# Row maxima as bf16 pieces, alternating scores and normalisation moved to GpSimd, in an eight-core attention stack

**Trace summary.** The page is one execution under the profiler, slowest core; times in us unless marked ns, Lnnn a source line. Parts: engine busy times, 40 slices in busy tenths (PEclk is TensorE's granted clock), DMA queues, the critical chain, the costliest instruction groups (busy, mean ns, idle before and its releaser), DMA issues.

```text
span 262.6 us, 8027 instructions; the slowest of 8 cores (257.4 to 262.6 us)
## 1 busy us (share of the span) xinstructions
PE 238.5 (91%) x3364; PEld 168.1 (64%) x3364; DVE 165.1 (63%) x413; ACT 128.4 (49%) x249; POOL 116.0 (44%) x142
## 2 busy tenths in 40 slices
PE   6688999999998999999999999969979989788882
PEld 4435576767765667777687767757957766566431
DVE  4315488767799658885984662668467633955534
ACT  2444365756556245657545534445546714853051
POOL 6287687656777256887455311021273001620100
PEclk9999999999999579999999999997999999999997
DMA  6999600000000000000000000000000000000000
GB/s 125 335 331 355 220 4 4 4 2 2 2 2 2 2 1 2 2 2 4 2 2 2 4 2 2 2 0 2 0 1 4 4 0 2 0 2 0 0 2 20
DMA packets 1620, 9.59 MB, mean 37 GB/s; under 512 B 176, under 2 KB 560, under 8 KB 1072
## 3 DMA queue, kind: packets, MB, share of 16 engines
q1 hardware_dynamic: 1584, 9.08, 10.9%
HBM read 8.95 MB, written 0.13 MB: 35 GB/s over the span
## 4 chain that ended last, share of the span: by engine, by line
PE 74%; DVE 10%; issue 6%; ACT 4%; DMA 3%; POOL 1%; POOLq 0%; SPq 0%; DVEq 0%; ACTq 0%
PE psO L1662 12%; PE psT L1639 10%; PE psT L1627 8%; PE psS L1610 8%; PE psK L1585 4%; PE psV L1597 3%; DMA x<-x_tiles 3%; PE psK L1586 3%; PE psS L1034 2%; PE psK L1569 2%; PE psK L330 2%; PE psS L587 2%; PE psV L1681 2%; PE psQ L1708 1%; PE psK L572 1%
## 5 line engine op out<-in xcount | busy, mean ns | idle before, releaser
L1439 DVE TENSOR_REDUCE maxes<-psS 128x16 f32<-128x1024 f32 x32 | 39.1, 1221 | 20.1 <-PE psS L1610 20.0
L1840 POOL TENSOR_TENSOR kx<-kT,w_A 128x1024 f32<-128x1024 f32 x16 | 32.1, 2004 | 29.7 <-ACT kT L1767 29.7
L1610 PE MATMUL psS<-kx,qT 32*64 32x256 f32 x512 | 40.1, 432 | 0.8 <-DVE maxes L1439 0.8
L1627 PE MATMUL psT<-maxwide,maxpick 32*64 32x512 f32 x256 | 37.3, 653 | 1.6 <-DVE maxwide L1446 1.6
L1639 PE MATMUL psT<-qx,kT 32*64 32x256 f32 x512 | 34.8, 387 | 0.0
L1846 POOL TENSOR_TENSOR qx<-qT,w_A 128x1024 f32<-128x1024 f32 x16 | 30.3, 1895 | 6.3 <-PE psT L1639 5.4
L1775 ACT ACTIVATE shifted<-psT 128x1024 f32<-128x1024 f32 x16 | 16.4, 1024 | 31.0 <-PE psT L1639 31.0
L1639 PEld LDWEIGHTS psT<-qx,kT 32*64 32x64 f32 x512 | 20.1, 138 | 13.4 <-issue 8.5
L1775 ACT ACTIVATE probs<-psT 128x1024 f32<-128x1024 f32 x16 | 16.4, 1024 | 21.9 <-PE psT L1639 21.8
L1610 PEld LDWEIGHTS psS<-kx,qT 32*64 32x64 f32 x512 | 18.6, 146 | 7.5 <-issue 4.6
L1662 PEld LDWEIGHTS psO<-vbd,probs 128*64 128x64 f32 x512 | 17.0, 143 | 5.9 <-issue 5.9
(11 more groups left out here) (319 smaller groups left out, 474.0 us busy)
## 6 DMA issues: line engine op xcount, KB each, us to landing
w_D<-weights_D SPq DMA_DIRECT2D x1, 2608.0 KB, 27.1
w_F<-weights_F SPq DMA_DIRECT2D x1, 1536.0 KB, 12.3
w_C<-weights_C SPq DMA_DIRECT2D x1, 1256.0 KB, 18.4
context<-ctx_T SPq DMA_DIRECT2D x1, 1024.0 KB, 16.2
x<-x_tiles SPq DMA_DIRECT2D x1, 896.0 KB, 7.9
w_E<-weights_E SPq DMA_DIRECT2D x1, 637.5 KB, 28.0
w_A<-weights_A SPq DMA_DIRECT2D x1, 329.0 KB, 5.9
w_B<-weights_B SPq DMA_DIRECT2D x1, 321.5 KB, 12.9
```

The costliest lines, as they stand in the source:

```text
L1439: nc.vector.tensor_reduce(maxes[:, k % 2, 2 * half:2 * half + 2, 0:2 * HG], psSS[:, :].rearrange("p (g r m) -> p g r m", g=2, m=S), AX.X, ...
L1610: last = nc.tensor.matmul(psS[g % 2][o:o + 64, (b // 2) * 256:(b // 2) * 256 + 256], qT4[rows_of(g), k % 4, batch(b)], kx2[rows_of(g), k % ...
L1627: nc.tensor.matmul(psT[g % 2][64 * e:64 * e + 64, :], maxpick[rows_of(g), e, :], maxwide[rows_of(g), m % 2, :], start=True, stop=False)
L1840: nc.gpsimd.tensor_tensor(kx2[:, k % 2, :, :], bc(kT4[:, k % 4, :], 1, HG), bc(w("headmask"), 2, TOK), ALU.mult).then_inc(t.kx.sem, 1)
```

**Timings so far.**

| | before |
|---|---|
| profiled execution, its span | 262.6 us (slowest of 8 cores, 257.4 to 262.6) |
| time of the three runs | 266.13 us (265.52 to 266.92) |
| TensorE busy | 238.5 us, 91% |
| VectorE busy | 165.1 us, 63% |
| ScalarE busy | 128.4 us, 49% |
| GpSimd busy | 116.0 us, 44% |
| chain that ended last | TensorE 74%, VectorE 10%, issue 6%, ScalarE 4% |
| 130 to 140 us: busy PE, DVE, ACT, POOL of 10 us | 10.00, 7.59, 4.94, 6.06 |
| 80 to 90 us, the same | 8.37, 8.44, 3.53, 5.59, granted clock 0.77 |
| 90 to 100 us, the same | 10.00, 5.63, 4.27, 4.70, granted clock 0.72 |
| POOL `kx`, `qx`, 128x1024 | 16 of 2004 ns, 16 of 1895 ns |
| POOL `in_rstd`, `in_negmean`, `in_shift`, 128x2 | 16 each, 698, 195, 194 ns |
| ACT `xn`, 128x128 (apply) | 32 of 483 ns |
| DVE `maxwide`, 128x512 | 16 of 688 ns |
| DVE `in_vareps`, 128x2, between 30 and 150 us | 8 of 706 ns, 3 of 897 ns |

**Reference program.**

```python
def attn(x, w_qkv, b_qkv, gamma, beta):            # stage 1
    q, k, v = split_heads(layer_norm(x, gamma, beta) @ w_qkv.T + b_qkv)
    scores = einsum('bhqd,bhkd->bhqk', q, k) / sqrt(8)
    return merge(softmax(scores, -1) @ v)

def xattn(query, ctx, ...):                        # stage 2: K and V from ctx, 4 kv heads shared by 16 heads
    return merge(softmax(Q @ K.T / sqrt(8), -1) @ V) @ w_o.T + b_o

x = x + attn(_layernorm(x))
x = x + xattn(_layernorm(x), ctx_1024)
x = x + ffn(_layernorm(x))                         # 8 experts, top 2; its weights are means over all tokens
x = x + L1_attn(...); x = x + L1_xattn(...); x = x + L1_ffn(x)
```

**Modification.**

- The row maxima (float32) are split on VectorE into three pieces whose upper halves, read as bf16, sum to the value. The upper halves are transposed in bf16, copied to `maxT` (128x128 bf16), and added into `psT` by 16 bf16 matmuls of 128 columns in each block; before it was 4 float32 matmuls of 512 columns (each two instructions) from `maxwide`.
- In a block, natural and transposed scores alternate by halves (natural, transposed, natural, transposed); before, all natural ones came first.
- The variance plus epsilon is one two-tensor instruction. The shift (`negmean`, `shift`) is gone: the normalisation is applied as (x - mean) * rstd in one tensor_scalar per tile, on GpSimd from item 2 on (on VectorE for items 0 and 1), no longer on ScalarE.
- Each head mask on GpSimd is four tensor_scalar products of 128x256 in place of one tensor_tensor of 128x1024.

```diff
-          ("A_bq", 1), ("A_bk", 1), ("A_bv", D), ("gamma", 1), ("beta", 1), ("maxpick", 2), ("maxsign", HG)],
+          ("A_bq", 1), ("A_bk", 1), ("A_bv", D), ("gamma", 1), ("beta", 1), ("maxpick", 2 * HG)],
...
-        maxwide = sb("maxwide", [P, 2, 2 * HG * S])
-        maxpick = sb("maxpick", [P, 2, S])
+        upper = maxes[:].bitcast(BF16).rearrange("p k g (s half) -> p k g s half", half=2)[:, :, :, :, 1]
+        maxT = sb("maxT", [P, 2, P], BF16)
+        maxpick = sb("maxpick", [P, 2 * HG, S], BF16)
+        psMax = psQ[:, 0:P // 2].bitcast(BF16)
...
-        def pipe_norm_stats(dve, n, j, src, b, older, twice=False):
+        def pipe_norm_stats(dve, n, j, src, b, freed, count, twice=False):
             for a in range(2):
                 nc.vector.bn_stats(b.stats[:, a, :], src(a)).then_inc(n.stats.sem, 1)
             dve.wait_ge(n.stats.sem, n.stats.at(2 * j + 2))
-            wait(dve, n.shift, older)
+            wait(dve, freed, count)
             nc.vector.memset(carrier[:], 0.0)
             for a in range(2):
                 nc.vector.bn_aggr(b.mv[:, a, :], b.stats[:, a, :]).then_inc(n.aggr.sem, 1)
             dve.wait_ge(n.aggr.sem, n.aggr.at(2 * j + 2))
-            if twice:
-                nc.vector.tensor_scalar(b.vareps[:], b.mv[:, :, 1:2], 1.0 + EPS, EPS * EPS, ALU.mult, ALU.add).then_inc(n.vareps.sem, 1)
-            else:
-                nc.vector.tensor_scalar(b.vareps[:], b.mv[:, :, 1:2], EPS, None, ALU.add).then_inc(n.vareps.sem, 1)
-
-        def pipe_norm_factors(pool, n, j, b, older):
-
-            pool.wait_ge(n.vareps.sem, n.vareps.at(j + 1))
-            wait(pool, n.normed, 2 * older)
-            nc.gpsimd.tensor_tensor(b.rstd[:], b.vareps[:], minus_half[:], ALU.pow).then_inc(n.rstd.sem, 1)
-            nc.gpsimd.tensor_tensor(b.negmean[:], b.mv[:, :, 0:1], minus_one[:], ALU.mult).then_inc(n.rstd.sem, 1)
-            pool.wait_ge(n.rstd.sem, n.rstd.at(2 * j + 2))
-            nc.gpsimd.tensor_tensor(b.shift[:], b.negmean[:], b.rstd[:], ALU.mult).then_inc(n.shift.sem, 1)
-
-        def pipe_norm_apply(act, n, j, src, b, older):
-
-            act.wait_ge(n.shift.sem, n.shift.at(j + 1))
-            wait(act, n.xT_ps, older)
+            nc.vector.scalar_tensor_tensor(out=b.variance[:], in0=b.mv[:, :, 1:2], scalar=1.0 + EPS if twice else 1.0,
+                                           in1=guards[:, int(twice), :, :], op0=ALU.mult, op1=ALU.add).then_inc(n.var.sem, 1)
+
+        def pipe_norm_factors(pool, n, j, b):
+
+            pool.wait_ge(n.var.sem, n.var.at(j + 1))
+            nc.gpsimd.tensor_tensor(b.rstd[:], b.variance[:], minus_half[:], ALU.pow).then_inc(n.rstd.sem, 1)
+
+        def pipe_norm_apply(eng, instructions, n, j, src, b, older):
+
+            eng.wait_ge(n.rstd.sem, n.rstd.at(j + 1))
+            wait(eng, n.xT_ps, older)
             for a in range(2):
-                nc.scalar.activation(b.xn[:, a, :], src(a), ACT.Identity, bias=b.shift[:, a, :], scale=b.rstd[:, a, :]).then_inc(n.normed.sem, 1)
+                instructions.tensor_scalar(b.xn[:, a, :], src(a), b.mv[:, a, 0:1], b.rstd[:, a, :], ALU.subtract,
+                                           ALU.mult).then_inc(n.normed.sem, 1)
...
-        def pipe_max_wide(dve, k):
+        def pipe_max_split(dve, k):
+
+            per = 2 * HG
+            for n in range(PIECES - 1):
+                if n == 0:
+                    wait(dve, t.rowmax, 2 * k + 2)
+                else:
+                    wait(dve, t.split, 2 * k + n)
+                whole, cut = slice(n * per, n * per + per), slice(n * per + per, n * per + 2 * per)
+                nc.vector.tensor_tensor(maxes[:, k % 2, :, cut], maxes[:, k % 2, :, whole], upper[:, k % 2, :, whole],
+                                        ALU.subtract).then_inc(t.split.sem, 1)
+
+        def pipe_max_copy(dve, k):
             wait(dve, t.max_ps, k + 1)
             wait(dve, t.tsc, 2 * (k - 1))
-            nc.vector.tensor_tensor(maxwide[:, k % 2, :].rearrange("p (t h q) -> p t h q", t=2, h=HG),
-                                    bc(psQ[:, 0:P].rearrange("p (t q) -> p t q", t=2), 2, HG),
-                                    bc(bc(w("maxsign"), 1, 2), 3, S), ALU.mult).then_inc(t.wide.sem, 1)
+            nc.vector.tensor_copy(maxT[:, k % 2, :], psMax[:, :]).then_inc(t.wide.sem, 1)
...
-                pipe_max_wide(dve, i - 1)
+                pipe_max_copy(dve, i - 1)
             if there(i):
                 pipe_max(dve, i, 0)
             if there(i + 3):
                 pipe_stats(dve, i + 3)
+                if i + 3 < APPLIED_BY_DVE:
+                    pipe_apply(dve, nc.vector, i + 3)
...
             if there(i):
                 pipe_max(dve, i, 1)
+                pipe_max_split(dve, i)
...
-        def natural_scores(pe, k, pairs):
-
-
-            for g, b in pairs:
-                o = 64 * (b % 2)
-                last = nc.tensor.matmul(psS[g % 2][o:o + 64, (b // 2) * 256:(b // 2) * 256 + 256], qT4[rows_of(g), k % 4, batch(b)],
-                                        kx2[rows_of(g), k % 2, :, batch(b)], start=True, stop=True)
+        def natural_scores(pe, k, half, n):
+
+            for b in (2 * n, 2 * n + 1):
+                for g in (2 * half, 2 * half + 1):
+                    o = 64 * (b % 2)
+                    last = nc.tensor.matmul(psS[g % 2][o:o + 64, n * 256:n * 256 + 256], qT4[rows_of(g), k % 4, batch(b)],
+                                            kx2[rows_of(g), k % 2, :, batch(b)], start=True, stop=True)
             return last
+        def minus_maxima(pe, k, half):
+
+            for h in range(HG):
+                for e in range(2):
+                    for g in (2 * half, 2 * half + 1):
+                        to = psT[g % 2][64 * e:64 * e + 64, :].rearrange("p (n h q) -> p n h q", n=2, h=HG)
+                        nc.tensor.matmul(to[:, :, h, :], maxpick[rows_of(g), e * HG + h, :], maxT[rows_of(g), k % 2, :],
+                                         start=(h == 0), stop=False)
+
+        def transposed_scores(pe, k, half, n):
+
+            for e in range(2):
+                for g in (2 * half, 2 * half + 1):
+                    last = nc.tensor.matmul(psT[g % 2][64 * e:64 * e + 64, n * 256:n * 256 + 256], kT4[rows_of(g), k % 4, batch(2 * e + n)],
+                                            qx2[rows_of(g), k % 2, :, batch(2 * e + n)], start=False, stop=(n == 1))
+            return last
+
         def pipe_block(pe, i, half):
             m, over = (i - 2, 1) if half == 0 else (i - 1, 0)
-            scored = (2 * over, 2 * over + 1)
             if there(m):
-                if m == 0:
-                    pe.wait_ge(init.consts.sem, init.consts.at(2))
                 wait(pe, t.wide, m + 1)
                 wait(pe, t.qx, m + 1)
                 wait(pe, t.exp, 2 * m + over)
-                for e in range(2):
-                    for g in scored:
-                        nc.tensor.matmul(psT[g % 2][64 * e:64 * e + 64, :], maxpick[rows_of(g), e, :], maxwide[rows_of(g), m % 2, :],
-                                         start=True, stop=False)
+                minus_maxima(pe, m, over)
             if there(i):
                 wait(pe, t.kx, i + 1)
                 wait(pe, t.qk, 2 * i + 2)
                 wait(pe, t.rowmax, 2 * i + half)
-                natural_scores(pe, i, [(g, b) for b in range(PB) for g in (2 * half, 2 * half + 1)]).then_inc(t.nat.sem, 1)
-            if there(m):
-                for n in range(2):
-                    for e in range(2):
-                        for g in scored:
-                            b = 2 * e + n
-                            last = nc.tensor.matmul(psT[g % 2][64 * e:64 * e + 64, n * 256:n * 256 + 256],
-                                                    kT4[rows_of(g), m % 4, batch(b)],
-                                                    qx2[rows_of(g), m % 2, :, batch(b)], start=False, stop=(n == 1))
-                last.then_inc(t.tsc.sem, 1)
+            for n in range(2):
+                if there(i):
+                    nat = natural_scores(pe, i, half, n)
+                    if n == 1:
+                        nat.then_inc(t.nat.sem, 1)
+                if there(m):
+                    tsc = transposed_scores(pe, m, over, n)
+                    if n == 1:
+                        tsc.then_inc(t.tsc.sem, 1)
         def pipe_max_transpose(pe, k):
-            wait(pe, t.rowmax, 2 * k + 2)
+            if k == 0:
+                pe.wait_ge(init.consts.sem, init.consts.at(2))
+            wait(pe, t.split, 2 * k + 2)
             wait(pe, t.wide, k)
             wait(pe, c.logits, k - 4 - PAIRS + 1)
-            nc.tensor.transpose(psQ[:, 0:P], maxes[:, k % 2, :, :].rearrange("p g s -> p (g s)"), ident).then_inc(t.max_ps.sem, 1)
+            nc.tensor.transpose(psMax[:, :], upper[:, k % 2, :, :].rearrange("p g s -> p (g s)"), identb[:]).then_inc(t.max_ps.sem, 1)
...
-            if there(i + 3):
-                pipe_apply(act, i + 3)
```

(58 more changed lines are left out.)

**Outcome.** Run time went up by 9.4%.

The kernel after takes 290.47 us (289.73 to 293.39) against 265.82 us for the kernel before in the same comparison: ratio 1.094, 95% interval 1.090 to 1.099. It is 9.4% slower where about 6% faster was forecast. Some executions are longer than the others of the same kernel, with a lower granted clock on some cores; they are left out of every time and ratio given here, and each time is the median of the rest.

What follows compares the result with a forecast made beforehand. TensorE was taken to bound the 16-item pipeline. Shorter blocks 11 us, smaller transpose 1, relieved conversion stall 5 and start about 1 sum to 18 us, less 1 for handovers: 249 us, range 241 to 257.

Steps and rivals of the forecast that it cites:

- shorter products on GpSimd: Mask products on GpSimd: shorter ones, with no 0.7 us variance waits, should give back most of VectorE's conversion stall, 5 us.
- the rival below: GpSimd, 16 items: eight 0.73 us products plus the rest exceed 8.5 us per item against 7.83; about 277 us, chance 0.05.
- The step on TensorE: Blocks of maxima and scores: 1.88 to about 1.5 us each, 0.35 to 0.4 saved, 11 us over some 30 blocks.
- The step from TensorE's time to the kernel's time: Pipeline of 16 items: TensorE bounds the kernel, so its savings shorten the kernel's time, less 1 us for handovers.
- handovers: Between engines, such as exponentials that free psT just before the next block: 1 us taken off the 18 us gain.
- The stall of 5 us on VectorE's conversions: VectorE's conversion at 81.01 took 2.01 us, the block due at 80.6 started at 85.69; giving back most gains 5 us.

**Why the prediction was wrong.**

The prediction was 249 us (241 to 257) for a measured 290.47, ratio 1.094 (1.090 to 1.099).

**The main cause of the outcome: GpSimd became the engine that sets the pace.** The head masks, written as eight products of 128x256 an item with a scalar per partition, take 0.93 to 0.97 us each, 119.0 us in all where two products of 128x1024 an item took 62.4. Between 20 and 150 us GpSimd was busy for 128.57 of 130 us. With this one edit made alone in the kernel before, the time was 291.04 us (ratio 1.100, 1.091 to 1.109). With it alone undone in the kernel after, it was 266.49 us (ratio 1.008). In the kernel after TensorE waits for what GpSimd does last in an item, the normalised tokens (5.04 us at 117.6 us, behind 4.89 us of `qx` products and the power), and pays a second time: its mean granted clock in the stretch fell from 0.96 to 0.76, and the products with V behind a pause took 1.83 us instead of 1.04. From the first to the last row maximum of the 16 items it took 162.8 us instead of 134.5.

**The step that failed.** The sum counted "shorter products on GpSimd" as a relief and priced their work at nothing; GpSimd's item was added up only for the rival below, and not with the price that it has. The profile before was enough for that: a product of 1024 elements took 1.89 to 2.00 us and an addition of 256 elements 0.73, so four short instructions had to be dearer than one long one. The prediction had this as its rival, at over 8.5 us an item and 277 us, and gave it a chance of 5%. It came about, and worse, in the kernel after: GpSimd's item is 8 x 0.947 + 2 x 0.82 + 0.72 + 0.68 = 10.6 us, and 0.7 more with the router's power. The prediction gives no reason for the low chance. Nor was the 0.73 us an upper bound, since it belongs to another kind of instruction. The time rose by 25 us and not by 16 x (10.6 - 7.83) = 44, since before the change too an item took 8.6 us on average, from maxima to maxima, and not the 7.83 of an undisturbed one; after it, it took the 10.6.

**It is the kind of instruction.** The same four products with the mask column as a broadcast second tensor took 0.613 us each, and the kernel after with them 258.35 us, 32 us less and 2.3% under before (ratio 0.977, 0.970 to 0.984). The Trainium skill (GPSIMD Engine Reference, 4.1 Engine selection) calls one-input operations on this engine "roughly line-rate" and two-input ones about twice slower than on VectorE. The first half is not borne out by this case's traces, and the measurement decides: the one-input apply of 128x128 with two scalars per partition took 0.80 us on GpSimd and 0.44 us on VectorE in the same kernel (medians), and the one-input product of 128x256 is 1.5 times as long as the two-input one on the same engine (0.926 against 0.613 us).

**The step on TensorE was right in direction and too small.** The blocks of maxima and scores were to fall from 1.88 to 1.5 us; at full clock one took 1.21 us. The short bf16 matmuls and the alternation together do what was said; neither was run alone.

**The step from TensorE's time to the kernel's time failed too.** With masks and normalisation as before, so that only pieces, alternation and the epsilon form were left, the time was 263.92 us (ratio 0.998, 0.994 to 1.002), not some 17 us less. Two shortened blocks an item are 1.34 us, 21 us over 16 items, and hardly any of it arrived. The prediction took 1 us off for handovers. Between 20 and 150 us TensorE had 14 us of gaps instead of 2.7, and a granted clock of 0.86 instead of 0.96; as an estimate from busy time and clock that is 11 us lost to gaps and 11 us to the clock, all that the blocks had saved. In the trace of this run VectorE is held: conversions took 2.00 and 2.12 us beside mask products of GpSimd of 2.07 and 2.15 us, where one that met no product took 0.48, and the row maxima queue behind them. With the products short (0.61 to 0.67 us), the same TensorE parts gained 7.0 us (254.02, from two runs, against 261.02). So part of the missing gain goes with the long instructions on GpSimd, and the hold on VectorE is what the traces show of them; the two were not taken apart. The Trainium skill (GPSIMD Engine Reference, 1. Specifications) says that GpSimd shares its SBUF interfaces with VectorE, with contention for VectorE's instructions in a two-port mode or with two inputs from SBUF. The traces agree for two inputs: conversions rewritten with a second operand from SBUF, which took 0.7 us by themselves, lasted 2.2 to 2.4 us beside a product. Conversions with one tensor lasted 2.0 us there; no run shows in which mode they ran.

**What stays open.** 7 of some 21 us were seen. With short products TensorE still had 8.0 us of gaps between 20 and 150 us, at a clock of 0.89. What makes the gaps that are left, the order of VectorE's instructions or the chain from the maxima through their split and transposes, was not isolated; VectorE was busy for 97 us of the 130 with the long products and 92 with the short ones, so it is not its load alone. Leaving out VectorE's six conversions with the long products kept brought only 2.4 us (3.0 us under the kernel before instead of 0.6), so those instructions alone are not it.

**The stall of 5 us on VectorE's conversions** was rightly priced: with short two-tensor products as the only edit the kernel before went from 265.42 to 261.02 us, and the two items around the stall took 15.3 us instead of 20.6. In the kernel after the conversions also take 0.42 to 0.79 us, and it brings nothing there, as GpSimd sets the pace.

**The move of the normalisation to GpSimd** was not priced in the sum. With long products it cost 2.6 us (266.49 with it, 263.92 with the normalisation back on ScalarE).

**What to carry to other kernels.**

When a change relieves the engine that sets the pace, add up one item's work on every other engine, with the new instructions in it, before believing the gain; here one line of addition on GpSimd (8 x 0.73 us and more against 3.9) would have told against the forecast. A duration of one kind of instruction is no price for another kind of the same size: on GpSimd a product with a scalar per partition took 1.5 times the product with a broadcast tensor. And a faster TensorE is paid only if its partners keep up, since a gap can cost clock too: 21 us of shorter blocks brought 0.6 us beside 2 us instructions on GpSimd and about 7 us beside 0.6 us ones.

**What the runs showed of the hardware that was not expected.**

- On GpSimd a 128x256 float32 product with a scalar per partition took 917 to 938 ns in 64 of 64 cases on the keys, the two-tensor product of the same size 613 ns; a 128x128 subtract-and-multiply with two such scalars about 0.80 us.
- A VectorE instruction of 0.4 to 0.7 us lasted 1.9 to 2.4 us beside a 2 us product on GpSimd, one-tensor and two-tensor alike, even the cast of 8x512 elements (1.99 us before, 2.26 us in its two-tensor form).
- A pause of TensorE can be paid twice: in the run with only the TensorE parts the granted clock was 0.50, the level of 1.2 GHz, from 77 to 83 us after pauses between 72 and 77 us, and 1.00 from 60 to 70 us, where TensorE was busy for 9.1 of 10 us.
